# Layer 0 of an eight-core mixing network: the weight product on raw x, the channel mixing behind it

## The diff under test

Layer 0 multiplies the raw, turned x (loaded once, as the residual's layout) by the merged W0, with x as the stationary operand, so that the result stands with rows on the partitions; ScalarE keeps it in SBUF, and the mixing matrix is applied behind it, half by half. The mixed bias is spread once, into bank 0, and VectorE adds it, times the row sums of merged W0, to the residual. GpSimd now forms the lo part of x and the sum of W0's chunks. The low-rank factors and their coefficients (a pack of their own, loaded by ScalarE's queue) are loaded first; the pack of the hidden layers comes behind W0. The hidden layers, attention and the placing of attention stand between parts of the first half's weight product. Layer 1's ScalarE casts of the MLP pieces are moved: the first up piece behind all windows, the first down piece behind the gates of the second half, its last two chunks behind the second tile of layer 2. Large tiles are declared first in SBUF, the small packs behind them.

```diff
@@ -85,13 +85,14 @@
 FIRST, FIRST_W = columns(
     ("condT", B), ("W0_0", P), ("W0_2", P), ("b0_0", 1), ("b0_2", 1), ("W1_0", P), ("W1_2", P), ("b1_0", 1),
     ("b1_2", 1), ("W2_0", MK), ("W2_2", MK), ("b2", 2 * MK), ("in_tile", T), ("place", P),
-    ("coef", ER), ("scal", ER), ("cw1", P), ("cw3", P),
+    ("cw1", P), ("cw3", P),
     ("fside", 1))
 FIRST_PARTS = {"first": slice(0, FIRST["cw1"].start), "third": slice(FIRST["cw1"].start, FIRST_W)}
 MIXP, MIXP_W = columns(("mask", NB), ("bk0", MK), ("bk2", MK), ("wk0", C * MK), ("ident", P), ("adapter", 1),
                        ("wk2", C * MK), ("lower", E1 * E1))
 MIXP_PARTS = {"mix_a": slice(0, MIXP["wk2"].start), "mix_b": slice(MIXP["wk2"].start, MIXP_W)}
 MERGE, MERGE_W = columns(("Bf0", D), ("A0", D), ("Bf1", D), ("A1", D))
+COEFS, COEFS_W = columns(("coef", ER), ("scal", ER))
 MERGE_PARTS = {"merge0": slice(0, MERGE["A0"].stop), "merge1": slice(MERGE["Bf1"].start, MERGE_W)}
 LATER, LATER_W = columns(("bias0", S), ("bias2", S), ("outb", S), ("interb", FK), ("A1", S * NF1), ("A2", S * R2))
 LORA, LORA_W = columns(("B1", D), ("B2", D))
...
@@ -128,53 +129,56 @@
         psum = ctx.enter_context(nc.psum_tensor("psum", [P, 8, 512], F32))
+        act2 = hi_lo("turned", [P, S * ROWS])
+        hid = {part: sb(f"hidden_{part}", [P, HID_SLOTS, ROWS], F32R) for part in ("hi", "lo")}
+        piece_all = {part: [sb(f"piece_{part}{n}", [P, S * (WIDE2 if n == W2 else D)], F32R)
+                            for n in range(SPLIT_SLOTS)] for part in ("hi", "lo")}
+        band = hi_lo("band", [P, 2, SHIFTS, P])
...
@@ -352,23 +354,23 @@
                 sp.dma_start(raw[:, W0, 2 * n:2 * n + 2].rearrange("p s f -> p (s f)"),
                              a["pieces"][W0][:, 2 * n * D:2 * (n + 1) * D]).then_inc(w0_loaded[n], 16)
-            load_first("first")
             load_merge("merge0")
             load_merge("merge1")
+            load_w0(0)
+            load_x(0)
+            load_w0(1)
+            load_first("first")
             load_mix("mix_a")
-            load("xr", rows_all[:, 0:T * D])
-            for n in range(2):
-                load_w0(n)
-            for h in range(HALVES):
-                load_x(h)
+            load_x(1)
             load("bands", bands[:])
             load_first("third")
             load("later", later[:])
+            load_piece(W2)
             load_mix("mix_b")
-            load_piece(W2)
             load("lora", lora[:])
             sp.wait_ge(w0_lo, S)
+            sp.wait_ge(w0_summed, 1)
             load_piece(up_piece(0))
             sp.wait_ge(piece_split, W2)
             sp.wait_ge(w2_summed, 1)
...
@@ -412,9 +414,23 @@
                 last.then_inc(piece_split, 1)
+            def x_low(h):
+                for m in range(2):
+                    pool.wait_ge(x_hi, 2 * h + m + 1)
+                    nc.gpsimd.tensor_tensor(input_part(act2["lo"], m, h), res_half(h)[:, 2 * m:2 * m + 2],
+                                            input_part(act2["hi"], m, h).bitcast(F32), ALU.subtract)\
+                        .then_inc(x_lo, 1)
+            x_low(0)
+            pool.wait_ge(w0_added, 2)
+            link(nc_sum(w_sum[:], raw[:, W0, 0], raw[:, W0, 1], ALU.add))
+            pool.wait_ge(w0_added, 3)
+            link(nc_sum(w_sum[:], w_sum[:], raw[:, W0, 2], ALU.add))
+            x_low(1)
+            pool.wait_ge(w0_added, 4)
+            nc_sum(w_sum[:], w_sum[:], raw[:, W0, 3], ALU.add).then_inc(w0_summed, 1)
+            small_low(BANDS, *small_bands)
             pool.wait_ge(mix_ready, 1)
-            pool.wait_ge(w0_lo, S)
-            small_low(BANDS, *small_bands)
             pool.wait_ge(loaded["mix_b"], 16)
             mixing_products(nc.gpsimd, 1, 2).then_inc(prod2_ready, 1)
             piece_low(W2)
...
@@ -488,43 +504,64 @@
                     last = product(psum[0:w.shape[1], bank, s * SUM_W:(s + 1) * SUM_W], w, ones[:, 0:SUM_W])
                 last.then_inc(sums_done, 1)
+            def do_sums0(bank):
+                pe.wait_ge(w0_summed, 1)
+                for s in range(S):
+                    product(psum[:, bank, s * SUM_W:(s + 1) * SUM_W], w_sum[:, tile(s)], ones[:, 0:SUM_W])
+                pe.wait_ge(loaded["third"], 16)
+                for s in range(2):
+                    last = product(psum[:, bank, S * SUM_W + s * B:S * SUM_W + (s + 1) * B],
+                                   first[:, FIRST[("cw1", "cw3")[s]]], condT)
+                last.then_inc(sums0_done, 1)
+            def do_z0(h, k):
+                for n, (i, j) in enumerate(TERMS):
+                    pe.wait_ge(w0_lo if i == "lo" else w0_hi, k + 1)
+                    pe.wait_ge(x_lo if j == "lo" else x_hi, 2 * h + k // 2 + 1)
+                    for t in range(HT * h, HT * (h + 1)):
+                        last = product(psum[:, t, :], act2[j][:, k * ROWS + t * P:k * ROWS + (t + 1) * P],
+                                       piece[i][W0][:, k, :], k == 0 and n == 0, k == S - 1 and n == 2)
+                        if k == S - 1 and n == 2:
+                            last.then_inc(z0_done, 1)
+            def do_mix0(h):
+                pe.wait_ge(y_kept, HT * (h + 1))
+                for s in range(S):
+                    for t in range(HT):
+                        last = product(bank_pair(h)[:, s, t * P:(t + 1) * P], rows[:, HT * h + t, tile(s)],
+                                       mix[0][:, HT * h + t, :], s % 2 == 0 and t == 0, s % 2 == 1 and t == HT - 1)
+                    if s % 2:
+                        last.then_inc(mixed0, 1)
             pe.wait_ge(filled, 1)
             keep_warm(WARM)
+            for e in range(ER):
+                merge_rank(e, range(S))
             pe.wait_ge(loaded["first"], 16)
             hidden_layer(0, lambda s: condT)
-            keep_warm(2)
+            do_z0(0, 0)
             pe.wait_ge(h_gelu, 1)
             hidden_layer(1, lambda s: h0[:, s, :])
-            keep_warm(2)
+            do_z0(0, 1)
             do_attention()
-            keep_warm(4)
-            pe.wait_ge(loaded["merge0"], 16)
-            merge_rank(0, range(3))
+            for k in range(2, S):
+                do_z0(0, k)
             pe.wait_ge(att_ready, 1)
-            product(psum[:, 3, 0:T * 2 * MK], first[0:B, FIRST["place"]],
+            pe.wait_ge(w0_added, S)
+            product(psum[:, 7, 0:T * 2 * MK], first[0:B, FIRST["place"]],
                     att_tiles[:].rearrange("p t n k -> p (t n k)")).then_inc(att_placed, 1)
-            merge_rank(0, range(3, S))
-            pe.wait_ge(loaded["merge1"], 16)
-            merge_rank(1, range(S))
-            def do_mix0(s):
-                for t in range(T):
-                    last = product(psum[:, s, tile(t)], rows[:, t, tile(s)], mix[0][:, t, :], False, t == T - 1)
-                last.then_inc(mixed0, 1)
-            def do_z0(h, k, n):
-                i, j = TERMS[n]
-                pe.wait_ge(w0_lo if i == "lo" else w0_hi, k + 1)
-                pe.wait_ge(x_lo if j == "lo" else x_hi, k + 1)
-                for s in range(S):
-                    if k == 0 and n == 0 and s % 2 == 0:
-                        pe.wait_ge(w0_added, 2 * h + s // 2 + 1)
-                    last = product(bank_pair(h)[:, s, :], piece[i][W0][:, k, tile(s)],
-                                   act2[j][:, k * ROWS + h * HR:k * ROWS + (h + 1) * HR],
-                                   k == 0 and n == 0 and s % 2 == 0, k == S - 1 and n == 2 and s % 2 == 1)
-                    if k == S - 1 and n == 2 and s % 2:
-                        last.then_inc(z0_done, 1)
+            for k in range(S):
+                do_z0(1, k)
+            pe.wait_ge(y_kept, 1)
+            spread_bias(0, 0, True).then_inc(spread0_done, 1)
+            pe.wait_ge(y_kept, 2)
+            do_sums0(1)
+            pe.wait_ge(mix_ready, 1)
+            do_mix0(0)
+            do_mix0(1)
             def do_turn(h, ready):
...
@@ -553,25 +590,6 @@
                                                conv_pre[:, q % 2, b], ident)
                 last.then_inc(conv_turned, 1)
-            pe.wait_ge(att_kept, 1)
-            for s in range(S):
-                spread_bias(0, s, False)
-            pe.wait_ge(mix_ready, 1)
-            pe.wait_ge(loaded["xr"], 16)
-            for s in range(S):
-                do_mix0(s)
-            for k in range(S):
-                for n in range(3):
-                    do_z0(0, k, n)
-            pe.wait_ge(x_lo, S)
-            pe.wait_ge(loaded["third"], 16)
-            for s in range(2):
-                last = product(psum[:, 0, s * B:(s + 1) * B], first[:, FIRST[("cw1", "cw3")[s]]], condT)
-            last.then_inc(ctx_done, 1)
-            for k in range(S):
-                for n in range(3):
-                    do_z0(1, k, n)
             do_turn(0, x1_done)
             pe.wait_ge(small_split, BANDS)
             pe.wait_ge(filled, 5)
...
@@ -761,16 +780,28 @@
                 act.wait_ge(w0_added, q + 1)
```

(132 more changed lines are left out.)

21 lines of the change are left out of this document (8 added, 13 removed).

## The computation

```python
# layer 0: mix the 32 channels by a matrix chosen per batch, then a 512x512 product
h = gelu(cond @ W0 + b0); h = gelu(h @ W1 + b1)
att = softmax(h @ W2 + b2)                        # 8 candidates
agg_w = einsum('bk,koi->boi', att, weight)        # 32x32 per batch
agg_b = att @ bias_k
y = einsum('boi,bih->boh', agg_w, x) + agg_b[:, :, None]
x = x + y @ W.T + bias + einsum('ebsr,eor,e->bso', y @ A, Bf, coeffs * scales)
# layer 1: x + gated_lora(conv1d(x) + context), top 2 of 4 experts
# layer 2: as layer 0 (LoRA per batch)      layer 3: conv1d, then 512 -> 2048 -> 512 with gelu
```

## Where the time went without the edit

| | |
|---|---|
| time, median of 3 runs | 187.08 us (184.69 to 188.16) |
| profiled execution, slowest core | span 185.6 us |
| spans of the eight cores | 181.2 to 185.6 us |
| TensorE busy | 176.1 us (95%), 966 matmuls |
| VectorE, ScalarE, GpSimd busy | 71.5, 70.5, 59.9 us |
| HBM read, written | 15.64 MB, 1.05 MB |
| the chain that ended last | PE 79%, POOL 6%, DVE 5%, DMA 3%, ACT 3% |

### Profiler output for the unedited kernel

One profiled execution on the slowest core, in us unless ns is written; L12 is line 12 of the kernel. 1 busy time (PEld: TensorE's weight loads), 2 busy tenths in 40 slices (PEclk: granted clock), 3 DMA queues, 4 the chain that ended last, 5 costly groups with the idle time before them and its releaser, 6 DMA issues.

```text
span 185.6 us, 2436 instructions; the slowest of 8 cores (181.2 to 185.6 us)
## 1 busy us (share of the span) xinstructions
PE 176.1 (95%) x966; PEld 148.8 (80%) x966; DVE 71.5 (39%) x150; ACT 70.5 (38%) x133; POOL 59.9 (32%) x56
## 2 busy tenths in 40 slices
PE   7999999995989999999999999999999999999990
PEld 7945999883879999988897888888888888888860
DVE  1249577981458518676515211111011111011151
ACT  3416562745133831132298207263252722201200
POOL 2000019999600081000079706428082460000000
PEclk9999999999699999999999999999999999999999
DMA  6899967054300005000003350230600000000033
GB/s 118 214 313 302 371 248 226 5 162 155 136 0 4 0 0 198 32 0 0 4 0 118 124 212 0 72 157 0 226 0 0 4 0 0 0 0 0 0 127 103
DMA packets 4107, 16.85 MB, mean 91 GB/s; under 512 B 512, under 2 KB 1280, under 8 KB 2816
## 3 DMA queue, kind: packets, MB, share of 16 engines
q1 hardware_dynamic: 4032, 16.69, 27.4%
q10 hardware_dynamic: 64, 0.00, 0.0%
HBM read 15.64 MB, written 1.05 MB: 90 GB/s over the span
## 4 chain that ended last, share of the span: by engine, by line
PE 79%; POOL 6%; DVE 5%; DMA 3%; ACT 3%; issue 1%; DVEq 0%; POOLq 0%; ACTq 0%
PE psum L442 77%; POOL piece_lo L410 3%; DMA piece_raw<-in_pieces 3%; DVE residual L1008 2%; DVE piece_lo L952 1%; POOL scratch L311 1%; PE psum L552 1%; POOL band_lo L403 1%; DVE turned_lo L958 1%; PE psum L533 1%; ACT merge_pack L822 1%; ACT piece_hi L818 1%; DVE piece_raw L948 1%; ACT turned_hi L766 0%; ACT rows L867 0%
## 5 line engine op out<-in xcount | busy, mean ns | idle before, releaser
L410 POOL TENSOR_TENSOR piece_lo<-piece_raw,piece_hi 128x512 fp32r<-128x512 f32 x36 | 48.1, 1367 | 65.4 <-ACT piece_hi L818 49.4
L1168 DVE TENSOR_TENSOR hidden_lo<-scratch,hidden_hi 128x512 fp32r<-128x512 f32 x16 | 12.7, 791 | 67.3 <-ACT hidden_hi L908 67.3
L903 ACT ACTIVATE scratch<-psum,later_pack 128x512 f32<-128x512 f32 x16 | 11.0, 688 | 46.3 <-PE psum L442 46.3
L442 PE MATMUL psum<-hidden_hi,piece_hi 128*128 128x512 f32 x64 | 25.3, 395 | 0.0
L442 PE MATMUL psum<-hidden_lo,piece_hi 128*128 128x512 f32 x64 | 25.2, 394 | 0.0
L442 PE MATMUL psum<-hidden_hi,piece_lo 128*128 128x512 f32 x64 | 25.2, 394 | 0.0
L442 PE MATMUL psum<-turned_hi,piece_hi 128*128 128x512 f32 (+1 forms) x104 | 23.2, 345 | 0.0
L818 ACT CAST piece_hi<-piece_raw 128x512 fp32r<-128x512 f32 x36 | 19.7, 618 | 8.7 <-DMA piece_raw<-in_pieces 8.7
L442 PE MATMUL psum<-turned_hi,piece_lo 128*128 128x512 f32 (+1 forms) x104 | 22.8, 341 | 0.0
L442 PE MATMUL psum<-turned_lo,piece_hi 128*128 128x512 f32 (+1 forms) x104 | 22.7, 340 | 0.0
L442 PEld LDWEIGHTS psum<-turned_hi,piece_lo 128*128 128x128 f32 x104 | 17.1, 190 | 2.4
(11 more groups left out here) (143 smaller groups left out, 245.2 us busy)
## 6 DMA issues: line engine op xcount, KB each, us to landing
piece_raw<-in_pieces SPq DMA_DIRECT2D x9, 1024.0 KB, 4.9
merge_pack<-in_merge SPq DMA_DIRECT2D x2, 512.0 KB, 8.0
rows<-in_xr SPq DMA_DIRECT2D x1, 1024.0 KB, 10.8
piece_raw<-in_pieces SPq DMA_DIRECT2D x2, 512.0 KB, 13.3
residual<-in_xT SPq DMA_DIRECT2D x2, 512.0 KB, 14.7
out<-rows SPq DMA_DIRECT2D x3, 256.0 KB, 2.7
lora_pack<-in_lora SPq DMA_DIRECT2D x1, 512.0 KB, 17.5
bands<-in_bands SPq DMA_DIRECT2D x1, 384.0 KB, 15.2
```

The costliest lines, as they stand in the source:

```text
L410: last = nc.gpsimd.tensor_tensor(part["lo"], raw[:, n % RAW_SLOTS, q], part["hi"].bitcast(F32), ALU.subtract)
L442: return nc.tensor.matmul(dst, lhsT, rhs, start=start, stop=stop)
L903: nc.scalar.activation(hidden[:, f % 2], up_ps(f), ACT.Gelu_apprx_tanh, bias=later[:, LATER["interb"]][:, f:f + 1]).then_inc(gelu, 1)
L1168: nc.vector.tensor_tensor(hid["lo"][:, slot], hidden[:, f % 2], hid["hi"][:, slot].bitcast(F32), ALU.subtract).then_inc(hid_lo, 1)
```

## Timing with the edit

Change in run time: +6.5%.

The changed kernel takes 198.07 us (median of 4 runs, 196.92 to 198.82); the kernel before took 186.74 us beside it (4 runs). The ratio is 1.065 with a 95% interval of 1.057 to 1.073: 11.3 us slower. 188.0 us had been forecast, with a range of 181.5 to 191.5 us. Some executions of either kernel are up to 10% longer at a lower clock on some of the cores; medians and ratios here leave them out.

A forecast was written before the change was run, and what follows sets the result against it. TensorE was taken to bound the kernel (176.1 of 185.6 us busy). Features 1.5 us late gave 187.1 + 1.5 = 188.6 us, drawn to 188.0 us by some chance of gains; range 181.5 to 191.5 us.

The forecast's parts named there:

- a wait of 2.09 us ahead of the features: TensorE's idle time before layer 1's features at 45.90 us; caused by late casts, ended by their move, absorbing part of 3.8 us.
- the rest of the kernel is the same work: Everything after layer 1's features start, forecast at about 47.4 us, was taken as unchanged, leaving the kernel 1.5 us late.
- The start: Up to the weight product: hidden layers' pack landing and W0's merge ending about 14 to 15 us, work continuing from 14.7 us.
- The mixing last, with VectorE in series: Layer 0's mixing, 3.6 us to 33.0 us, has nothing behind it to hide VectorE's bias additions and W2 summing.
- Eight bias additions: New VectorE work behind layer 0's mixing: 3.3 us, from about 29.8 to 33.1 us, before the first half's residual.
- the sum of W2's chunks: VectorE's summing, formerly hidden between residual halves: 4 us from 34.8 us, so the second half ends near 40.5 us.
- the second turn: TensorE's turn of the second half, whose residual was put near 40.5 instead of 36.75 us.
- The first turn: TensorE's turn after the first half's residual, which ends at 34.8 us: turns start where they did, 34.67 us.
- The other side: Strongest way to a faster kernel: aligned tiles shorten matmul spacing a few per cent over 140 us, or early pack: 181 us.

## Looking back

### Why the prediction was wrong

**The main cause, which the prediction took for a gain.** It said that ScalarE's moved casts would end a wait of 2.09 us ahead of the features, and that the rest of the kernel is the same work. The wait did shrink, to 0.35 us. But the move of the first up piece's casts behind layer 1's windows, with the LoRA pack's cast behind them, made GpSimd, which reads both, idle for 5.42 us and then work until 59.5 us, over VectorE's gates (56.4 to 60.5 us). The gates took 4.1 instead of 2.2 us, TensorE stood idle 2.25 us for them, and behind this its granted clock was 0.50 from 62 to 72 us, on work that then took 17.9 us instead of 13.3. With these two casts alone put back the kernel took 193.1 instead of 198.1 us, the gates 2.2 us, the gap 0.37 us, and the clock stayed at 1.00 there. Keeping the clock up by filler products in four gaps, with every wait left in place, gave 191.0 us. Against the kernel before, timed beside each, the loss fell from 11.3 us to 5.3 and 4.8 us; the two gains, 6.0 and 6.5 us, overlap, as both contain the 4.6 us of the low stretch. So the failed step is "the rest of the kernel is the same work": the work was the same, but ten microseconds of it ran at half the clock. The granted clock had not been a term of the sum at all, though the trace before already showed it: behind waits of 1.28 to 2.09 us ahead of the features the clock from 46 to 52 us was 0.72 on five cores, and 1.00 on the three whose wait was 0.86 us or less.

The Trainium skill has both mechanisms. "SBUF — State Buffer", section "Who interferes with whom", says that a VectorE instruction with two SBUF inputs contends with a GpSimd instruction that reads SBUF, and that one with a single SBUF input, outside VectorE's two-port modes, does not. The trace agrees: beside GpSimd the comparison with two inputs took 1.08 us instead of 0.19, and the reduction with one input right behind it 0.15 us as before. "TensorE: Matmul & The Clock Gate", section "What's actually happening", has two clocks, 1.2 GHz for an idle array and 2.4 GHz for a busy one; the trace agrees with the two levels, 0.50 and 1.00, and with a fall behind idle time.

**The start: mis-sized by 4 us.** The prediction had the merge of W0 end and the hidden layers begin at 14.7 us. That is where it put the landing of their pack, and the pack did land at about 14.4 us; for the end of the merge it had no row. The merge ran from 9.54 to 18.90 us, and the hidden layers began at 18.74 us. Loading the factors first brought no earlier merge (9.73 us before): VectorE scaled them only at 9.00 us, behind the ids, which landed at 7.55 us, and with the coefficients there at 2.7 us and the ids' work moved away the factors themselves landed at 8.0 to 9.2 us. Before the change TensorE did the hidden layers in this time; now it stood idle for 4.72 us, and the merge that followed ran largely at the low clock (0.59 from 10 to 15 us) and took 9.36 us, where with fillers ahead of it it took 7.03 us.

**The mixing last, with VectorE in series: right in mechanism and size.** Eight bias additions were put at 3.3 us (measured 3.23), the sum of W2's chunks at 4 us (3.7), the second turn 5.7 us behind the first (5.3; 2.9 before). With the sum moved away the second turn came 2.9 us behind the first again, but the kernel gained only 2.4 us, since the sum then stood ahead of the gates. The first turn was forecast where it had been, 34.67 us, and came at 39.72 us: 4.0 us of this are the late start, and 0.9 us are TensorE's wait for the attention tiles, where VectorE's small product with two inputs took 1.24 us beside GpSimd instead of 0.21. The forecast had put GpSimd's new work on x at nothing.

**The other side: half right.** The prediction named aligned tiles as the strongest way to a faster kernel, by a few per cent. The kernel before with only the new order of tiles ran at a ratio of 0.993 (0.989 to 0.997), the down products 0.227 instead of 0.233 us apart. It is real, and about a tenth of what is lost elsewhere. That alignment is what does it was not shown: only the order was changed.

**What stays open.** With the casts back, 5.3 us remain over the kernel before. An estimate from the traces puts them on the merge at the low clock (2.3 us: 9.36 against 7.03), on the first turn (3.1 us: with fillers, so at full clock, it still came 28.0 us behind the start of the merge, before the change 24.9) and on the second turn's lag behind the first (2.5 us), less the tiles' gain of 1.4 us. That is 6.5 us; that the rest falls into the wait of up to 2.09 us that the kernel before had ahead of the features is argued, not shown. No run removed these and nothing else. When the start, the serial work and the casts were treated together, with the sum of W2 given to GpSimd, the kernel took 194.1 us: the gates then came while GpSimd was still busy, the gap was 4.56 us on the slowest core, and the clock fell again on all eight cores. A version with the sum on neither engine's path was not tried.

### What to carry to other kernels

Where TensorE is 95% busy, cost a gap by what the granted clock does behind it, not by its length: here 2.25 us of idle time were followed by ten microseconds at 0.50, worth 4.6 us. Look in the trace before for a low slice of the clock behind a wait that is already there. Before moving a cast or a split "off the path", look at what the engine that reads it will then lie over: GpSimd's work under VectorE's small two-input operations stretched them up to tenfold, and these were the path. And a load that is put first is not there first when the engine needs it; what had filled the wait for it must be kept in its place.

### What the runs showed of the hardware

VectorE operations with two inputs of 128x32 elements took 0.18 us alone and up to 1.86 us beside GpSimd's large ones; three small operations with two inputs in the changed kernel, of 1.08, 0.87 and 1.24 us, each ended within 0.1 us of the end of the GpSimd operation beside them, and a reduction with one input kept its 0.15 us. The granted clock fell on different cores of one execution and not on others for nearly the same gap: with a gap of 1.7 us the mean clock behind it was 0.63 to 0.76 on four cores (spans of 190.9 to 191.5 us), 0.88 on one and 1.00 on three (185.6 to 188.1 us), so such a gap makes the time uneven between cores. The order of tiles in SBUF alone changed the spacing of fp32r matmuls of 512 columns from 0.233 to 0.227 us; which address decides it was not tried.
